# Softmax weights kept as bytes, transposed two key tiles to a word and spread by GpSimd

### What does this kernel compute?

```python
q = _fq_sym(q * scale, axis=-1)          # 8-bit integers times a step for each row
k = _fq_sym(k, axis=-1)
v = _fq_sym(v, axis=2)
attn = jnp.einsum('bhqd,bhkd->bhqk', q, k)
attn = jax.nn.softmax(attn.astype(jnp.float32), axis=-1)
attn = _fq_unsigned(attn, axis=-1)       # s = max / 255; round(x / s) in 0..255, times s
out = jnp.einsum('bhqk,bhkd->bhqd', attn, v)
out = jnp.transpose(out, (0, 2, 1, 3)).reshape(B, N, C)
return out @ Wp + bp
```

### What does the change do?

The bytes are stored as bytes, with the two bytes of a 16-bit word from two neighbouring key tiles, so a transpose moves 128x1024 words. GpSimd then copies the transposed bytes, one by one, to float16, three pairs after the pair whose bias it makes (UNPACK_LAG). The products with -1024, the sums of the values and the memset of 0x6400 are gone. GpSimd takes the maximum of the two halves and multiplies it in one operation, which takes the small maximum off VectorE; the weighing is seven pairs behind instead of six, and the projection makes four products 512 wide instead of eight 256 wide. The core of the diff:

```diff
-LAG = 6
+LAG = 7
+UNPACK_LAG = 3
...
-        E = t.sb("E", [P, RING, KEYS], F16)
-        ET = t.sb("ET", [P, RING, NT, P], F16)
+        E = t.sb("E", [P, RING, KEYS], U8)
+        EP = t.sb("EP", [P, RING, NT // 2, P], U16)
+        ET = t.sb("ET", [P, RING, NT // 2, 2, P], F16)
...
                     if later(q, 1) or h >= RING:
-                        hold(weighed, u - RING + 1)
-                    sp.dma_start_transpose(ET[:, h % RING], E[:, h % RING]).then_inc(et_in[h % RING], 16)
+                        hold(unpacked, u - RING + 1)
+                    sp.dma_start_transpose(EP[:, h % RING], E[:, h % RING].bitcast(U16)).then_inc(ep_in[h % RING], 16)
...
                 if first == 0:
-                    pe.wait_ge(et_in[h % RING], (unit(q, h) - h % RING) * 4 + 16)
+                    pe.wait_ge(unpacked, unit(q, h) + 1)
...
-                for s in range(first, last):
-                    nc.tensor.matmul(o, minus[:], g.VSUM[:, s, h * HD:(h + 1) * HD], start=(s == 0), stop=False)
-                    for k in range(SEG * s, SEG * s + SEG):
-                        ins = nc.tensor.matmul(o, ET[:, h % RING, k, :], g.VI[:, k, h * HD:(h + 1) * HD],
-                                               start=False, stop=(k == NT - 1))
+                for k in range(first, last):
+                    ins = nc.tensor.matmul(o, ET[:, h % RING, k // 2, k % 2, :], g.VI[:, k, h * HD:(h + 1) * HD],
+                                           start=(k == 0), stop=(k == NT - 1))
...
-                    if half == 0 and before:
-
-                        hb = before[1]
-                        dve.wait_ge(maxed, 2 * unit(*before) + 2)
-                        nc.vector.tensor_tensor(nbias[:, hb, 0:1], top[:, hb, 0:1], top[:, hb, 1:2], ALU.max).then_inc(scaled, 1)
...
-                    pool.wait_ge(scaled, u + 1)
-                    unit_of = NQS[:, bass.ds(q, 1), h:h + 1].rearrange("p a h -> p (a h)")
-                    nc.gpsimd.tensor_tensor(nbias[:, h, 1:2], nbias[:, h, 0:1], unit_of, ALU.mult).then_inc(biased, 1)
-                    pool.wait_ge(biased, 2 * u + 1)
-                    nc.gpsimd.tensor_tensor(nbias[:, h, 1:2], nbias[:, h, 1:2], LN[:], ALU.add).then_inc(biased, 1)
+                    if h == 0:
+                        nc.gpsimd.tensor_copy(NQ[:], row_tile(NQS, q)).then_inc(unit_in, 1)
+                        hold(unit_in, q + 1)
+                    hold(maxed, 2 * u + 2)
+                    nc.gpsimd.tensor_scalar(nbias[:, h, 0:1], top[:, h, 0:1], top[:, h, 1:2], NQ[:, h:h + 1], ALU.max,
+                                            ALU.mult).then_inc(scaled, 1)
+                    hold(scaled, u + 1)
+                    nc.gpsimd.tensor_scalar(nbias[:, h, 1:2], nbias[:, h, 0:1], LN255, None, ALU.add).then_inc(biased, 1)
+                late = behind(q, h, UNPACK_LAG)
+                if late:
+                    r = late[1] % RING
+                    v = unit(*late)
+                    hold(ep_in[r], (v - r) * 4 + 16)
+                    if later(late[0], 1) or late[1] >= RING:
+                        hold(weighed, v - RING + 1)
+                    nc.gpsimd.tensor_copy(ET[:, r], EP[:, r].bitcast(U8).rearrange("p c (q b) -> p c b q", b=2)).then_inc(unpacked, 1)
...
-                    nc.scalar.activation(E[:, h % RING].bitcast(U8)[:, 0:2 * KEYS:2], SS[:, h % RING, :], ACT.Exp,
+                    nc.scalar.activation(E[:, h % RING].rearrange("p (c q b) -> p c b q", b=2, q=P),
+                                         SS[:, h % RING, :].rearrange("p (c b q) -> p c b q", b=2, q=P), ACT.Exp,
```

More of the change, by code:

```diff
@@ L19 @@
 U8 = mybir.dt.uint8
+U16 = mybir.dt.uint16
 U32 = mybir.dt.uint32
@@ L722 @@
 ROWS = 4 * HD
-SEG = 4
 QSCALE = float(1.0 / np.sqrt(HD).astype(np.float32))
@@ L911, in queries_and_value_steps @@
             t.sem(k) for k in ("qf", "qmax", "qunit", "qinv", "qback", "qq", "qround", "qp"))
-        v_turned, vtop, vunit, vinv, vdiag, v_spread, vinv_ready, vscaled, vi, vsum = (
-            t.sem(k) for k in ("v_turned", "vtop", "vunit", "vinv", "vdiag", "v_spread", "vinv_ready", "vscaled",
-                               "vi", "vsum"))
+        v_turned, vtop, vunit, vinv, vdiag, v_spread, vinv_ready, vscaled, vi = (
+            t.sem(k) for k in ("v_turned", "vtop", "vunit", "vinv", "vdiag", "v_spread", "vinv_ready", "vscaled", "vi"))
         block = t.block()
@@ L1068, in body @@
                                             ALU.subtract).then_inc(qround, 1)
[L1069 to L1079, removed]
             over_tiles(dve, body)
-            dve.wait_ge(vsum, NT)
+            dve.wait_ge(vi, NT)
 LN255 = float(np.log(255.0))
@@ L1104, in attention @@
         wp = t.sb("wp", [P, DC, D])
-        bpg, LN = t.sb("bpg", [P, D]), t.sb("LN", [P, 1])
+        bpg = t.sb("bpg", [P, D])
         QT = t.sb("QT", [P, HEADS, P], BF16)
         SS = t.sb("SS", [P, RING, KEYS])
-        E = t.sb("E", [P, RING, KEYS], F16)
-        ET = t.sb("ET", [P, RING, NT, P], F16)
+        E = t.sb("E", [P, RING, KEYS], U8)
+        EP = t.sb("EP", [P, RING, NT // 2, P], U16)
+        ET = t.sb("ET", [P, RING, NT // 2, 2, P], F16)
         top = t.sb("top", [P, HEADS, 2])
@@ L1112, in attention @@
         total, inv = t.sb("total", [P, HEADS]), t.sb("inv", [P, HEADS])
-        NQS = t.sb("NQS", [P, NT, HEADS])
-        minus = t.sb("minus", [P, P], F16)
+        NQS, NQ = t.sb("NQS", [P, NT, HEADS]), t.sb("NQ", [P, HEADS])
         ON = t.sb("ON", [P, D])
@@ L1121, in attention @@
         qt_in = [t.sem(f"qt_in{k}") for k in range(4)]
[L1122 to L1126, removed]
+        ep_in = [t.sem(f"ep_in{k}") for k in range(RING)]
+        w_in, b_in, waited, held, nqs, unit_in, next_in = (
+            t.sem(k) for k in ("w_in", "b_in", "waited", "held", "nqs", "unit_in", "next_in"))
+        scored, maxed, scaled, biased, exped, unpacked, weighed = (
+            t.sem(k) for k in ("scored", "maxed", "scaled", "biased", "exped", "unpacked", "weighed"))
         inverted, normed, o_turned, ot, projected, gained, x_biased, stats = (
@@ L1193, in weigh @@
             def weigh(q, h, first, last):
-                if isinstance(q, int) and q + h + first == 0:
-                    pe.wait_ge(made, 2)
                 if first == 0:
-                    pe.wait_ge(et_in[h % RING], (unit(q, h) - h % RING) * 4 + 16)
+                    pe.wait_ge(unpacked, unit(q, h) + 1)
                     if h % 8 == 0 and later(q, 1):
@@ L1201, in weigh @@
                 o = pO[:, h // 8, (h % 8) * HD:(h % 8 + 1) * HD]
-                for s in range(first, last):
-                    nc.tensor.matmul(o, minus[:], g.VSUM[:, s, h * HD:(h + 1) * HD], start=(s == 0), stop=False)
-                    for k in range(SEG * s, SEG * s + SEG):
-                        ins = nc.tensor.matmul(o, ET[:, h % RING, k, :], g.VI[:, k, h * HD:(h + 1) * HD],
-                                               start=False, stop=(k == NT - 1))
-                if last == NT // SEG:
+                for k in range(first, last):
+                    ins = nc.tensor.matmul(o, ET[:, h % RING, k // 2, k % 2, :], g.VI[:, k, h * HD:(h + 1) * HD],
+                                           start=(k == 0), stop=(k == NT - 1))
+                if last == NT:
                     ins.then_inc(weighed, 1)
@@ L1216, in project @@
                         pe.wait_ge(gained, done)
[L1217 to L1220, removed]
+                ins = nc.tensor.matmul(pP[:], OT[:, step, :], wp[:, step, :], start=(step == 0), stop=(step == DC - 1))
+                if step == DC - 1:
                     ins.then_inc(projected, 1)
@@ L1229, in body @@
                     if late:
-                        weigh(*late, 2 * half, 2 * half + 2)
+                        weigh(*late, half * NT // 2, (half + 1) * NT // 2)
                     if not live(done):
@@ L1239, in body @@
                             ins.then_inc(o_turned, 1)
-                    if LAG + 4 <= h < LAG + 4 + DC:
-                        project(done, 2 * (h - LAG - 4) + half)
+                    if LAG + 4 <= h < LAG + 4 + DC and half == 0:
+                        project(done, h - LAG - 4)
             over_row_tiles(pe, body)
@@ L1256, in body @@
             def body(q, h):
-                before = behind(q, h, 1)
                 if isinstance(q, int) and q == NT and h in (LAG, LAG + 4 + DC):
@@ L1305, in _, with hold @@
         def _(pool):
[L1306 to L1309, removed]
             pool.wait_ge(nqs, 2)
+            def hold(semaphore, value):
+                pool.wait_ge(semaphore, value)
+                pool.sem_inc(held, 1)
             def body(q, h):
@@ L1314, in body @@
                     u = unit(q, h)
-                    pool.wait_ge(scaled, u + 1)
-                    unit_of = NQS[:, bass.ds(q, 1), h:h + 1].rearrange("p a h -> p (a h)")
-                    nc.gpsimd.tensor_tensor(nbias[:, h, 1:2], nbias[:, h, 0:1], unit_of, ALU.mult).then_inc(biased, 1)
```

(15 more changed lines are left out.)

### What did one profiled run look like?

The page is one execution under the profiler, slowest core; times in us unless marked ns, Lnnn a source line. Parts: engine busy times, 40 slices in busy tenths (PEclk is TensorE's granted clock), DMA queues, the critical chain, the costliest instruction groups (busy, mean ns, idle before and its releaser), DMA issues. The chain is left out here.

```text
span 1519.2 us, 27505 instructions
## 1 busy us (share of the span) xinstructions
PE 1107.4 (73%) x8688; PEld 560.7 (37%) x8688; DVE 1174.6 (77%) x2252; ACT 954.1 (63%) x1042; POOL 250.7 (17%) x650
## 2 busy tenths in 40 slices
PE   1222278959995946777778777877877776999997
PEld 0111123324442412444444444444444443444443
DVE  6999688955666959899999999999999994333332
ACT  3777266861221648788888888888888882433332
POOL 2435010002336001111111111111111110000000
PEclk9755589989997978898998999899899987999999
DMA  8100274455552999999999999999999994343442
GB/s 344 57 28 14 75 196 111 125 157 143 108 113 42 228 249 167 199 210 210 210 211 209 211 206 210 211 210 211 211 210 211 207 207 153 78 83 82 98 98 73
DMA packets 736837, 242.19 MB, mean 159 GB/s; under 512 B 706592, under 2 KB 727072, under 8 KB 735648
## 3 DMA queue, kind: packets, MB, share of 16 engines
q1 hardware_dynamic: 724128, 220.39, 69.0%
q10 hardware_dynamic: 10944, 12.72, 2.5%
q0 software_dynamic: 1728, 8.65, 2.0%
HBM read 47.59 MB, written 16.91 MB: 42 GB/s over the span
## 5 line engine op out<-in xcount | busy, mean ns | idle before, releaser
L1269 DVE TENSOR_SCALAR_CACHE_REDUCE at_SS<-at_pS 128x1024 f32<-128x1024 f32 x512 | 612.3, 1221 | 35.8 <-PE at_pS L1189 34.4
L1354 ACT ACTIVATE at_E<-at_SS,at_nbias,QS 128x2048 uint8<-128x2048 f32 x256 | 536.4, 2097 | 106.2 <-DMA at_ET<-at_E 92.8
L1189 PE MATMUL at_pS<-KT,at_QT 128*128 128x512 bf16 x1024 | 343.7, 421 | 66.4 <-DVE at_SS L1269 45.6
L1203 PE MATMUL at_pO<-VSUM,at_minus 128*128 128x32 f16 x1024 | 161.9, 184 | 113.4 <-DMA at_ET<-at_E 112.0
L1203 PEld LDWEIGHTS at_pO<-VSUM,at_minus 128*128 128x128 f16 x1024 | 101.8, 99 | 269.3 <-DMA at_ET<-at_E 207.8
L1205 PE MATMUL at_pO<-VI,at_ET 128*128 128x32 f16 x4096 | 194.1, 178 | 0.0
L1205 PEld LDWEIGHTS at_pO<-VI,at_ET 128*128 128x128 f16 x4096 | 157.3, 98 | 39.5 <-issue 11.4
L1458 PE MATMUL f_pG<-KT,f_XT 128*128 128x512 f16 (+1 forms) x768 | 156.8, 365 | 11.7 <-DMA f_XT<-f_XP 10.1
L1317 POOL TENSOR_TENSOR at_nbias<-at_nbias,at_NQS 128x1 f32<-128x1 f32 x256 | 48.5, 190 | 545.4 <-DVE at_nbias L1275 545.4
L802 PE MATMUL kv_pKV<-kv_wkv,kv_CT 128*128 128x512 f32 x256 | 113.2, 602 | 12.3 <-DMA kv_CT<-in_ctx_cols 12.3
L1189 PEld LDWEIGHTS at_pS<-KT,at_QT 128*128 128x128 bf16 x1024 | 77.6, 102 | 111.0 <-DVE at_SS L1269 67.3
(11 more groups left out here) (208 smaller groups left out, 1546.8 us busy)
## 6 DMA issues: line engine op xcount, KB each, us to landing
f_raw<-in_w POOLq DMA_DIRECT2D x12, 704.0 KB, 4.8
wkv_rawW<-in_w SPq DMA_DIRECT2D x2, 4096.0 KB, 18.4
q_scratch<-qr_QT SPq DMA_DIRECT2D x16, 512.0 KB, 3.2
at_QT<-q_scratch ACTq DMA_DIRECT2D x64, 128.0 KB, 2.8
w_scratch<-f_tern ACTq DMA_DIRECT2D x12, 352.0 KB, 2.3
KT<-w_scratch SPq DMA_DIRECT2D x1, 4224.0 KB, 13.5
X<-in_x SPq DMA_DIRECT2D x4, 1024.0 KB, 7.7
wkv_C<-in_ctx_cols SPq DMA_DIRECT2D x8, 512.0 KB, 3.9
```

Source lines behind the costliest of these rows:

```text
L1189: ins = nc.tensor.matmul(pS[:, half, 512 * w:512 * w + 512], QT[:, h, :], g.KT[:, h, lo:lo + 512], start=True, stop=True)
L1203: nc.tensor.matmul(o, minus[:], g.VSUM[:, s, h * HD:(h + 1) * HD], start=(s == 0), stop=False)
L1269: nc.vector.tensor_scalar(SS[:, h % RING, half * HALF:(half + 1) * HALF], pS[:, half, :], 1.0, None, ALU.mult, ALU.max, accum_out=top[:, h ...
L1354: nc.scalar.activation(E[:, h % RING].bitcast(U8)[:, 0:2 * KEYS:2], SS[:, h % RING, :], ACT.Exp, bias=nbias[:, h, 1:2], scale=g.QS[:, bass ...
```

### How long did it take before?

| | us |
|---|---|
| median of 3 executions | 1529.38 (1526.3 to 1532.35) |
| span of the profiled execution, first to last instruction | 1519.2 |
| VectorE busy | 1174.6 (77%) |
| TensorE busy | 1107.4 (73%) |
| ScalarE busy | 954.1 (63%) |
| GpSimd busy | 250.7 (17%) |

### Did it help?

Slower: a run takes 2.8% more time than it did.

The changed kernel takes 1571.7 us in the median (1566.57 to 1577.21); the kernel before took 1529.25 us beside it. The ratio is 1.0283, with a 95% interval of 1.0251 to 1.0315: slower. The profiled execution took 1566.57 us, with a span of 1564.8 us against 1519.2.

The account below looks back on a forecast made before the run. VectorE was taken to bound the attention at about 2.55 us a pair instead of 2.64, with GpSimd just below at about 2.5; 0.09 us x 256 pairs is about 24 us off 1529, so 1505 us, range 1485 to 1660.

Parts of the forecast that it names:

- GpSimd's sum: Attention stage, GpSimd's work per pair: copy 1.9 us, two small operations 2 x 0.19 us, gaps, a sixteenth of an addition; about 2.5 us.
- Hardly any margin: Attention stage: GpSimd's need of about 2.5 us a pair was put just below VectorE's pace of about 2.55 us.
- The slower case: Attention, GpSimd's copy: at 1.24 ns per element it takes 2.54 us, GpSimd 3.15 us a pair, the kernel 1660 us; slower 0.37.
- the case in which VectorE sets the pace: Attention stage: VectorE stays the limit at about 2.55 us a pair, 0.09 us x 256 pairs, about 24 us off 1529.
- The rival: Attention, posed in the experiments: the chain's delay from maximum to copy, shared among four buffers, sets the pace; no chance given.
- The move of the small maximum: Attention stage: the change takes the small maximum off VectorE, which frees 0.07 us there.

### Why was the prediction wrong?

The main cause: GpSimd, whose operations run one after the other, became the engine that sets the pace. It needs 2.74 us for a pair (128 query rows, one head), 2.86 us with its share of the work for a new row (the next 128 query rows, 16 pairs), where a pair took 2.64 us before the change. Its own work on the bias, beside the new copy of the bytes, is what puts it over. With that work made as it was before the change, and the small maximum taken on VectorE by an operation with one input, the same kernel with the same 1.89 us copy took 1478.66 us, 3.3% less than the kernel before instead of 2.8% more.

- **GpSimd's sum was the step that failed.** The prediction took 1.9 us for the copy, 2 x 0.19 us for the two small operations, their gaps, and a sixteenth of an addition: about 2.5 us, just below VectorE. The copy was right, 1.891 us. The price of the small operations was that of the old ones, with two tensors. The new ones, with their scalars, took 0.381 and 0.222 us, and the second waits 0.20 us for the first, where the old pair had a gap of 0.07. Together that is 0.80 us rather than 0.45. Other gaps add some 0.05 us, and a new row about 1.9 us, or 0.12 a pair. The sum is 2.86 us.
- **"Hardly any margin" was right, and it should have weighed more.** The forecasts for VectorE (2.55 us) and for GpSimd (2.5 us) were 0.05 us apart, and of an error of 0.36 us in the second all but that margin went into the pace of a pair. The slower case was named for the right engine, but by way of a slow copy (2.54 us), and the copy took 1.891 us. That the measured time lies between the forecast and the 1660 us of that case is luck: its mechanism did not occur.
- **The Trainium skill (GPSIMD Engine Reference, "Engine selection") calls one-input operations on GpSimd roughly line-rate.** The trace agrees: 2048 elements took 1.891 us, and 1024 took 1.036 us with half of the copy left out. That is 0.835 ns per element beside a fixed part, where VectorE's evictions of 1024 elements start 1.15 us apart.
- **What was to be gained is there.** Transposes landed after 3.1 us instead of 4.7 us and ScalarE's waits for them ended. With half of the copy left out GpSimd had room, and the kernel took 1466.01 us, 64 us less than the kernel before. The prediction had put the case in which VectorE sets the pace at 24 us less. It priced VectorE's pair at 2.40 us, from two evictions (copies of half a pair's scores out of PSUM) that start 1.20 us apart. Evictions that follow one another directly start 1.15 us apart in the median, in the trace before too, so a pair took 2.44 us with all of a row's work against the 2.55 of the prediction.
- **The rival, that the delay of the chain from a maximum through bias, exponential, transpose and copy sets the pace, falls.** When the copy was put between the two small operations, GpSimd's wait for itself went, and the bias came some 1.9 us later after its maximum. With the copy also one pair further behind, the kernel took 1544.95 us, 27 us less than the changed kernel: the delay cost nothing, and 0.12 us of GpSimd's time came back 256 times, nearly. The later copy alone was not run, but in the changed kernel's trace the copy waits for no transpose that it could spare. With the copy left three pairs behind, the new order took 1576.83 us, for the copy then had to wait for its transpose, 9.5 us of 400: the delay matters once bias, exponential, transpose and copy have to fit between a pair's bias and that of the third pair after it.
- **The move of the small maximum was priced at the 0.07 us that it freed on VectorE, and not at what it cost on GpSimd.** With the maximum back on VectorE, with its two inputs, and the bias made as before, the kernel took 1541.04 us, 31 us less than the changed kernel, although that maximum now lasted 0.406 us in the mean, as it mostly ended only with GpSimd's copy. Taken as a reduction it lasted 0.150 us, did not follow the copy, and the kernel took 1478.66 us.

### What carries over to other kernels?

Price an operation in the form in which it will run: on GpSimd a one-column operation cost 0.19 us with two tensors, 0.22 us with a constant and 0.38 us with two scalars read from SBUF. Price the wait of an engine for its own result too: it cost 0.20 us in the changed kernel, whose waits on GpSimd are each followed by a semaphore increment (the helper `hold`), and 0.07 us in the kernel before, where they are not. Whether the increment makes the difference was not tested. When a large operation goes to an engine that already sits in the chain of every step, add up all of that engine's work for a step, gaps and per-row work too, and compare it with the pace; a margin of 0.05 us in 2.5 is none. Before a long GpSimd operation runs beside VectorE, look for VectorE operations with two SBUF tensors, and give them one where that can be done: here, with the small maximum on VectorE beside the copy, it took the kernel from 1541.04 to 1478.66 us.

### What was not expected of the hardware?

A VectorE operation of one column with two SBUF inputs lasted 0.155 us in the kernel before, where no GpSimd operation ran beside it, and up to 1.39 us beside GpSimd's copy: the longest shown started 0.52 us into the copy and ended 0.02 us after it. In that run, with the maximum back on VectorE as an operation on two tensors, the profile shows the delay as busy time of VectorE (398.11 us of 400), not as a wait. VectorE's evictions, which read PSUM, kept their 1.21 to 1.22 us beside the same copies, and a reduction with one SBUF input kept 0.15 us. The Trainium skill (SBUF — State Buffer, "Who interferes with whom") states this: "A DVE instruction with two SBUF inputs contends with a GpSimd instruction that reads SBUF". The runs here agree, with the numbers above.
